# Modulation steps spread over the first four main GEMMs, the first tiles multiplied by contraction tile, and the last result finished by halves

**Profile.** How to read it: one execution, slowest core, us unless ns; L and a number is a source line. 1 busy time by engine, 2 the same in 40 slices (tenths; PEclk the granted TensorE clock), 3 DMA queues, 4 the chain that set the end, 5 groups by cost and what they waited for, 6 DMA issues and landing times.

```text
span 2013.8 us, 27763 instructions; the slowest of 8 cores (2000.6 to 2013.8 us)
## 1 busy us (share of the span) xinstructions
PE 1961.7 (97%) x9952; PEld 904.2 (45%) x9952; DVE 1523.7 (76%) x1127; ACT 1220.3 (61%) x1468; POOL 90.5 (4%) x135
## 2 busy tenths in 40 slices
PE   6989899999999999999999999999999999999997
PEld 2444444444444444444444444444444444444443
DVE  3526679889578976889588967897688958888862
ACT  4644565657765587547755776548755775445483
POOL 0011100000000000000000000000000000000000
PEclk9999999999999999999999999999999999999999
DMA  9998898665587648855786568764885568527575
GB/s 301 316 318 248 240 300 264 199 220 201 177 214 229 247 153 199 239 210 203 172 223 221 202 186 214 227 250 144 202 231 216 212 165 223 199 104 204 194 165 149
DMA packets 64997, 432.00 MB, mean 215 GB/s; under 512 B 8672, under 2 KB 8896, under 8 KB 15584
## 3 DMA queue, kind: packets, MB, share of 16 engines
q1 hardware_dynamic: 46224, 330.47, 48.8%
q0 software_dynamic: 17296, 97.64, 21.8%
q10 hardware_dynamic: 1344, 2.11, 0.4%
HBM read 340.94 MB, written 89.26 MB: 214 GB/s over the span
## 4 chain that ended last, share of the span: by engine, by line
PE 91%; DMA 4%; DVE 2%; issue 1%; ACT 1%; SPq 0%; POOL 0%; DVEq 0%; ACTq 0%; POOLq 0%
PE z L562 17%; PE z L564 17%; PE z L567 17%; PE w L562 13%; PE w L564 13%; PE w L567 13%; DMA TT<-wmod 1%; DMA YB<-wmod 1%; DVE YB L777 1%; DMA XR<-wmod 1%; PE w L584 1%; PE z L584 1%; DMA YB<-a 1%; PE w L614 0%; ACT OR L1155 0%
## 5 line engine op out<-in xcount | busy, mean ns | idle before, releaser
L562 PE MATMUL z<-OR,WR 128*128 128x512 bf16 x1664 | 632.6, 380 | 21.9 <-DVE OR L684 17.9
L564 PE MATMUL z<-OR,WR 128*128 128x512 bf16 x1664 | 632.4, 380 | 0.0
L562 PE MATMUL w<-OR,WR 128*128 128x512 bf16 x1280 | 486.4, 380 | 0.0
L564 PE MATMUL w<-OR,WR 128*128 128x512 bf16 x1280 | 485.9, 380 | 0.0
L567 PE MATMUL z<-OR,WR 128*128 128x512 bf16 x1664 | 427.4, 379 | 0.0
L567 PE MATMUL w<-OR,WR 128*128 128x512 bf16 x1280 | 328.5, 379 | 0.0
L562 PEld LDWEIGHTS z<-OR,WR 128*128 128x128 bf16 x1664 | 163.1, 98 | 223.2 <-issue 31.4
L567 PEld LDWEIGHTS z<-OR,WR 128*128 128x128 bf16 x1664 | 163.0, 98 | 196.8 <-issue 1.0
L564 PEld LDWEIGHTS z<-OR,WR 128*128 128x128 bf16 x1664 | 163.1, 98 | 193.4 <-issue 1.7
L562 PEld LDWEIGHTS w<-OR,WR 128*128 128x128 bf16 x1280 | 125.5, 98 | 153.8 <-issue 6.7
L567 PEld LDWEIGHTS w<-OR,WR 128*128 128x128 bf16 x1280 | 125.2, 98 | 151.2 <-issue 0.3
(11 more groups left out here) (173 smaller groups left out, 2041.5 us busy)
## 6 DMA issues: line engine op xcount, KB each, us to landing
WR<-ws_d SPq DMA_DIRECT2D x168, 1024.0 KB, 7.1
XA<-x SPq DMA_DIRECT2D x32, 1024.0 KB, 15.2
SQ<-xt SPq DMA_DIRECT2D x28, 1024.0 KB, 6.9
out<-XC SPq DMA_DIRECT2D x28, 1024.0 KB, 11.9
out<-XC POOLq DMA_DIRECT2D x28, 1024.0 KB, 14.5
XC<-x POOLq DMA_DIRECT2D x21, 1024.0 KB, 10.5
XR<-wmod POOLq DMA_DIRECT2D x28, 512.0 KB, 11.7
SS<-mr_d POOLq DMA_DIRECT2D x14, 1024.0 KB, 6.7
```

Source lines behind the costliest of these rows:

```text
L562: te.matmul(ps[:], WR[:, wslot, 0, kk, c], OR[:, oslot, 0, kk, :], start=(first and kk == 0), stop=False, skip_group_check=True)
L564: te.matmul(ps[:], WR[:, wslot, 0, kk, c], OR[:, oslot, 1, kk, :], start=False, stop=False, skip_group_check=True)
```

**Old kernel.**

| what | value |
|---|---|
| time, median of 3 runs (lowest to highest) | 2016.35 us (2015.83 to 2018.42) |
| the profiled execution's own time | 2015.58 us |
| its span, slowest core (all cores) | 2013.8 us (2000.6 to 2013.8) |
| TensorE (PE) busy | 1961.7 us, 97% |
| VectorE (DVE), ScalarE (ACT) busy | 1523.7 us (76%), 1220.3 us (61%) |
| PE waits for wmod tiles, all together | 17.2 us in 9 waits |
| PE's first wait, for the first low part | 17.9 us |
| moved by DMA | 432.00 MB, 215 GB/s on average |

**Reference program.**

```python
mod = (silu(c) @ wmod).reshape(16, 6, 1, -1)
sa, ca, ga, sb, cb, gb = mod[:, 0], ..., mod[:, 5]
ga = (2 * (ga >= 0) - 1) * maximum(abs(ga), 0.25)      # gb likewise
h = layernorm(x) * (1 + ca) + sa
h = h @ w_in.T + b_in
y = scan(state = sigmoid(a) * state + b * h)           # along the 4096 tokens
x = x + ga * (y @ w_out.T + b_out)
h = layernorm(x) * (1 + cb) + sb
x = x + gb * tanh(h @ weight @ aux_weight1 @ aux_weight2 + bias)
```

**Patch.**

- The 26 modulation steps of the preparation begin at product 4 instead of 2, two to a product (three in products 12 and 14), where there were 37; the other 24 lie in the main GEMMs n = 0 to 3 instead of 13 in n = 0 and 1. More buffers that are idle at the time (YB, XC) take their tiles, and ScalarE's evictions and VectorE's plus_one and clamp move with them.
- The first weight and operand tiles are loaded by halves, ahead of the three small vectors, and split row by row; products 0 and 1 run with the contraction tile kk as the outer loop, so that a row can be multiplied as soon as its parts are there (plain_by_rows).
- In the last GEMM the third quarter is scaled block by block right after its tanh (c21_last) and accumulated by halves (add_last), and the second quarter is scaled before it. Two weight stores (prep_out(1, 0) and (1, 1)) are issued between loads of x.

The arithmetic is the same. The list of md_evict calls that is interleaved with ScalarE's preparation is rearranged to the new numbering and is left out below.

```diff
-R_COUNT = [1, 1, 1, 2, 1, 2, 3, 2, 4, 2]
+R_COUNT = [0, 0, 1, 1, 0, 2, 2, 1, 3, 2]
...
-for _p in range(2, 8):
-    for _m in (1, 3):
-        MOD_P[_p, _m] = len(MOD_P)
-for _p in range(8, 16):
-    for _m in ((1, 2, 3), (0, 1, 3), (0, 1, 2, 3))[_p % 2 + (_p == 9)]:
+for _p in range(4, 16):
+    for _m in (1, 2, 3) if _p in (12, 14) else (1, 3):
         MOD_P[_p, _m] = len(MOD_P)
 MOD_O = {}
-for _n, _o, _m in [(0, 0, _m) for _m in range(1, 4)] + [(0, 1, _m) for _m in range(4)] + [
-        (1, 1, _m) for _m in range(4)] + [(1, 2, 0), (1, 2, 1)]:
+for _n, _o, _m in ([(0, 0, _m) for _m in range(1, 4)] + [(0, 1, _m) for _m in range(4)]
+                   + [(1, 1, _m) for _m in range(4)] + [(1, 2, 0), (1, 2, 1)]
+                   + [(2, 0, 2), (2, 0, 3)] + [(2, 1, _m) for _m in range(4)]
+                   + [(3, 1, _m) for _m in range(4)] + [(3, 2, 0)]):
...
-MU = [0, 1, 2] * 13 + [3, 4, 5, 6] + [0, 1, 2, 7, 8]
+              (1, 2): last_of([u for (n_, o_, m_), u in MOD_O.items() if n_ == 1]),
+              (2, 2): last_of([u for (n_, o_, m_), u in MOD_O.items() if n_ == 2]),
+              (3, 2): last_of([u for (n_, o_, m_), u in MOD_O.items() if n_ == 3])}
+
+
+MU = ([0, 1, 2] * 8 + [0, 1] + [5, 6, 3, 4, 2, 0, 1] + [7, 8, 9, 10, 0, 1]
+      + [3, 4, 5, 6, 11, 12] + [0, 1, 2])
...
-               for R, q in ((YB, 3), (YB, 1), (XC, 3)) for b in range(2)]
+               for R, q in ((YB, 3), (YB, 1), (XC, 3), (XC, 0), (YB, 2)) for b in range(2)]
...
             def xr_load(k):
 
                 if k == 0:
-                    sy.wait_ge(s_md, 48)
+                    sy.wait_ge(s_md, 39)
                 else:
                     sy.wait_ge(s_add, k)
+                if k == 1:
+                    sy.wait_ge(s_md, 47)
                 sy.dma_start(out=XR[:], in_=x_h[k, RES_Q[3]]).then_inc(s_xr, 16)
...
+            for i in range(2):
+                for h in range((2, 1)[i]):
+                    k = slice(2 * h, 2 * h + 2) if i == 0 else slice(0, 4)
+                    sy.dma_start(out=SV[:, R_SLOT[i], k], in_=a1_h[W_QUAD[i], :, k]
+                                 ).then_inc(s_wd[i][h], 16)
+                    sy.dma_start(out=YB[:, O_QUAD[i], k], in_=a2_h[O_QUAD[i], :, k]
+                                 ).then_inc(s_od[i][h], 16)
             sy.dma_start(out=vecs[:], in_=vec_h).then_inc(s_vec, 16)
             sy.dma_start(out=silc[:], in_=c_h).then_inc(s_vec, 16)
             sy.dma_start(out=sel[:], in_=sel_h).then_inc(s_vec, 16)
-            raw_load(0)
-            sy.dma_start(out=YB[:, 0], in_=a2_h[0]).then_inc(s_yq[0], 16)
-            raw_load(1)
-            sy.dma_start(out=YB[:, 2], in_=a2_h[2]).then_inc(s_yq[2], 16)
...
             def mod_load(u):
                 if u == 0:
                     gp.wait_ge(s_olo, 3)
-                if MU[u] in (3, 4, 5, 6):
-                    gp.wait_ge(s_plo, 14)
-                if MU[u] in (7, 8):
+                if u == 26:
+                    gp.wait_ge(s_pc, 7)
+                if u == 28:
+                    gp.wait_ge(s_pc, 8)
+                if u == 33:
                     gp.wait_ge(s_pc, 12)
+                if u == 35:
+                    gp.wait_ge(s_plo, 20)
+                if u in (39, 41, 43):
+                    gp.wait_ge(s_lo, {39: 11, 41: 12, 43: 13}[u])
+                if u == 45:
+                    gp.wait_ge(s_add, 1)
+                if u == 47:
+                    gp.wait_ge(s_su, 4)
...
-            for u in range(48):
+            def add_last(h):
+
+                gp.wait_ge(s_scl, 4 * NCH - 2 + 2 * h + 2)
+                gp.wait_ge(s_sto[RES_Q[2]], 16 * NCH)
+                gp.dma_start(out=out_h[NCH - 1, RES_Q[2], :, 2 * h:2 * h + 2],
+                             in_=XA[:, G3_PLACE[2], 2 * h:2 * h + 2],
+                             accum_op=ALU.add).then_inc(s_oac[G3_PLACE[2]], 16)
+
+            for u in range(39):
                 mod_load(u)
             for n, (t, k) in enumerate(SEQ):
+                if n == 1:
+                    for u in range(39, 43):
+                        mod_load(u)
+                if n == 2:
+                    for u in range(45, 48):
+                        mod_load(u)
                 if ln_early(n) is not None and n > 1:
                     spread(ln_early(n))
                 if t == 3:
                     if ln_ahead(n) is None:
-                        for i in range(3 if n == NG - 1 else 4):
+                        for i in range(2 if n == NG - 1 else 4):
                             add_out(n, i)
+                        if n == NG - 1:
+                            add_last(0)
+                            add_last(1)
                     else:
                         add_out(n, 0)
                         add_out(n, 1)
...
                 if t == 2:
                     for i in range(3):
                         add_x(n, i)
+                        if n == 1 and i == 0:
+                            mod_load(43)
+                            mod_load(44)
...
+            def plain_by_rows(p):
+
+                for kk in range(4):
+                    if kk < 3:
+                        te.wait_ge(s_wpl, 3 * p + kk + 1)
+                        te.wait_ge(s_opl, 3 * p + kk + 1)
+                    else:
+                        te.wait_ge(s_wlo, p + 1)
+                        te.wait_ge(s_olo, p + 1)
+                    for m in range(4):
+                        c = slice(m * 128, m * 128 + 128)
+                        te.matmul(Z[m][:], WR[:, p, 0, kk, c], OR[:, p, 0, kk, :],
+                                  start=(p == 0 and kk == 0), stop=False, skip_group_check=True)
+                        te.matmul(Z[m][:], WR[:, p, 0, kk, c], OR[:, p, 1, kk, :],
+                                  start=False, stop=False, skip_group_check=True)
+                        mm = te.matmul(Z[m][:], WR[:, p, 1, kk, c], OR[:, p, 0, kk, :],
+                                       start=False, stop=(kk == 3), skip_group_check=True)
+                        if kk == 3:
+                            mm.then_inc(s_mm, 1)
...
+            for p in range(2):
+                plain_by_rows(p)
             te.wait_ge(s_ones, 1)
             te.wait_ge(s_sil, 1)
             te.wait_ge(s_vec, 48)
-            for p in range(16):
+            for p in range(2, 16):
...
-                                te.wait_ge(s_ev, ev_cnt(0, EV11, 3))
+                                te.wait_ge(s_ev, ev_cnt(n - 1, EV11, 3))
                             mod_step(MOD_O[n, o, m])
                         if o == 2 and m == 1 and le is not None and n > 1:
                             te.wait_ge(s_ev, ev_cnt(n - 1, EV11, 3))
+                            if n == 2:
+                                mod_out(MOD_LAST_O[2, 2][1])
...
+            def w_lo_rows(i, kk):
+                if kk < 3:
+                    ve.wait_ge(s_wph, 3 * i + kk + 1)
+                else:
+                    ve.wait_ge(s_whi, i + 1)
+                ve.tensor_tensor(WR[:, W_SLOT[i], 1, kk], SV[:, R_SLOT[i], kk],
+                                 WR[:, W_SLOT[i], 0, kk],
+                                 ALU.subtract).then_inc(s_wlo if kk == 3 else s_wpl, 1)
+
+            def o_lo_rows(i, kk):
+                if kk < 3:
+                    ve.wait_ge(s_oph, 3 * i + kk + 1)
+                else:
+                    ve.wait_ge(s_ohi, i + 1)
+                ve.tensor_tensor(OR[:, O_SLOT[i], 1, kk], YB[:, O_QUAD[i], kk],
+                                 OR[:, O_SLOT[i], 0, kk],
+                                 ALU.subtract).then_inc(s_olo if kk == 3 else s_opl, 1)
...
-                    ve.wait_ge(s_md, 48)
+                    ve.wait_ge(s_md, 31)
...
-            w_lo(0)
-            o_lo(0)
-            w_lo(1)
-            o_lo(1)
+            for i, ks in ((0, (0, 1)), (0, (2, 3)), (1, (0, 1, 2, 3))):
+                for kk in ks:
+                    w_lo_rows(i, kk)
+                for kk in ks:
+                    o_lo_rows(i, kk)
...
-            ve.wait_ge(s_mde, 16)
-            plus_one(1)
             apply(0, 0)
             prep_lo(1, 2)
-            apply(0, 1)
             prep_lo(1, 3)
             prep_s(1, 1)
             prep_s(1, 2)
+            apply(0, 1)
+            prep_lo(1, 4)
+            ve.wait_ge(s_mde, 16)
+            plus_one(1)
             apply(0, 2)
-            prep_lo(1, 4)
-            apply(0, 3)
             w_lo(9)
             prep_lo(1, 5)
             prep_s(1, 3)
+            apply(0, 3)
...
                 if n == 2:
+                    ve.wait_ge(s_mde, 40)
+                    plus_one(4)
+                if n == 3:
                     ve.wait_ge(s_mde, 48)
-                    plus_one(4)
                     clamp(5)
...
+            def w_hi_rows(i, kk):
+                if kk == 0 or (i == 0 and kk == 2):
+                    sc.wait_ge(s_wd[i][kk // 2], 16)
+                sc.activation(WR[:, W_SLOT[i], 0, kk], SV[:, R_SLOT[i], kk],
```

(194 more changed lines are left out.)

**Outcome.** The edit saved 0.84% of the run time.

The kernel with the change took 2000.51 us (median), 2016.7 us before; the ratio is 0.9916, 95% interval 0.9896 to 0.9935, so it is 16.2 us faster. Some executions, here and in the experiments, had one die at a lower clock; all that follows compares undisturbed ones or undisturbed dies.

What follows compares the result with a forecast made beforehand. TensorE, busy 97% of the span, was taken to set the end, so only its idle time could be saved. Savings of 8, 20 and 4 us, less 9 us of new waits, gave 1993 us, range 1983 to 2005.

Steps and rivals of the forecast that it cites:

- The start, 8 us: Before the first matmul: loading and converting half tiles, ahead of the small loads, brings it from 17.88 to about 10 us.
- The preparation, 16 us of idle time and 4.5 of clock: From 100 to 250 us: TensorE's idling, mostly for modulation weights, and lowered clock shrink with eleven steps fewer; about 20 us saved.
- The end, 4 us: After the last accumulation's issue: accumulating by halves some 5 us sooner frees the last store from full queues, saving 4 us.
- Nine us of new waits before the first main GEMM: Before the first main GEMM: the same weight preparation must fit in some 35 us less, giving back 9 us.
- The other side, 2022 us: Main GEMMs: 24 modulation steps each wait about 1.2 us, costing 29 us, plus 9 us at their start; slower: 0.04.

**Why the prediction was right, and where it was not.**

The forecast was 1993 us (1983 to 2005) as a sum of three savings, 8 us at the start, 20 in the preparation and 4 at the end, less 9 us of new waits; the kernel took 2000.5. The direction and the range held; the gain was 16.2 us instead of 23.

**Main cause.** The change saves 6.8 us until the first matmul, 11.2 us of waits for wmod tiles and 6.2 us after the last multiplication (means of eight cores), and gives 9.7 us of waits back in one new stall in GEMM 1. The stall is due to the wmod tiles that are now loaded during GEMM 0: six of 512 KB are queued together some 38 us ahead of a small store, where the kernel before had two. With these six cut to an eighth, and nothing else changed (such a kernel leaves out that part of the modulation), it took 1986.6 us and the waits in GEMM 0 and 1 fell from 13.2 to 3.6 us. So the stall, with the lower clock behind it, costs 13.9 us. The store also goes out earlier than before the change (at 295 to 299 us instead of 319 to 332 on the eight cores), so the queues have less time to empty. How much of the stall that makes is open: with the old start put back alone the store went out 5 us later and the waits stayed (13.5 us).

**The start, 8 us.** Right in mechanism and nearly in size: 17.88 to 10.59 us on the cores shown, 7.3 us. But it counts only because the modulation was spread as well. With the new start alone the waits for wmod grew from 11.5 to 16.9 us and nothing was left; with the start taken out of the whole change the mean span grew by 5.3 us. The reasoning that the next tiles come before TensorE asks held on the core shown (on three others TensorE waited 0.6 to 1.2 us for a low part of the first products), and it was not carried on to the wmod tiles, which come through the same full queues.

**The preparation, 16 us of idle time and 4.5 of clock.** The waits did vanish, 17.2 to 0.4 us on the slowest cores, and the clock stayed at 1.00 from 100 to 250 us. The sum took the slowest core's waits; in the mean of the eight cores they were 11.5 us. The clock that was saved was lost again behind the new stall (0.70 and 0.59 in 303 to 318 us on the slowest core), so the 4.5 us did not reach the end.

**The end, 4 us.** 10.7 to 6.6 us on the cores shown, by the route that was forecast: the last accumulation is issued at 1982.12 instead of 1997.34 us, VectorE's last operation, which the last store waits for, starts 10 us behind it instead of 6, and the four stores of 256 KB land in 4.8 us instead of 8.9 (medians). In the mean of the cores it was 6.2 us.

**Nine us of new waits before the first main GEMM.** This is the step that failed: weight preparation that must fit in less time was to make TensorE wait ahead of GEMM 0. It had the size of the mean (9.7 us) by luck; the place and the mechanism were wrong. From the first matmul to 300 us TensorE waits 0.3 us for wmod tiles in the mean of the cores, and no other wait there is longer than 1.2 us. On the slowest core GEMM 1 costs 14.6 us of waits and the clock behind them. Between the slowest cores of the two kernels the start saves 7.3 us, the wmod waits 16.8 and the end 4.1, and the waits from 270 to 420 us grow by 12.4 (3.0 to 15.4); that is 15.8 us, and the span fell by 15.2. So of the 7 us that the gain fell short of the forecast, about half is this step (12.4 instead of 9), and most of the rest is the preparation (16.8 instead of 20), as its clock was lost again. What stalls is a chain: an 8 KB store that used to land in 3.6 us finds the queues at a share of 1.00 and takes 11.8; ScalarE, in program order, waits for it ahead of a modulation eviction; the load after it takes 10.5 instead of 6.2 us; and VectorE, in program order, has two operations that need it (the mean is subtracted and the result scaled) ahead of a low part that TensorE needs. Issuing the load from GpSimd took ScalarE out of the chain and changed nothing (2001.3 us), because VectorE's wait took over. Moving these two operations behind the low part as well gave 1991.1 us.

The Trainium skill, page "DMA: Bandwidth & Descriptors", section "Issuing engines are not separate DMA queues", says that transfers issued by ScalarE, SyncE and GpSimd run on the same 16 DMA engines and interleave. The trace agrees: on GpSimd's queue the same load landed in 9.9 us in the mean, on ScalarE's in 10.5.

**How the store became slow.** Its 8 KB are 512 pieces of 16 bytes. The DMA view of the kernel after, slowest core, 296.6 to 311 us, has them beside the large transfers (queue: packets, MB, share of 16 engines):

```profile
q1 hardware_dynamic: 449, 3.30, 93.8%
q10 hardware_dynamic: 528, 0.01, 2.1%
```

Cut into 128 pieces the same bytes landed in 7.5 us in the mean instead of 11.8, with no core above 8.1 (17.7 with 512 pieces). The Trainium skill, page "DMA: Bandwidth & Descriptors", section "Queues, rings and completion order", says that a DMA engine takes turns between its queues packet by packet. An estimate by that rule: 32 pieces on each of 16 DMA engines, each behind one packet of 7.35 KB (3.30 MB by 449) at 20.4 GB/s per engine (327 by 16), are 11.5 us on top of the 3.7 in quiet queues, and 8 pieces are 2.9 us. That makes 15.2 and 6.6 us in all; measured were 11.8 (13.9 on the core of this view) and 7.5 us. So the direction agrees and the size only roughly. That it is this rule, and not another cost of each piece, was not separated.

**The other side, 2022 us.** It needed every modulation step in the main GEMMs to wait for ScalarE or a load. In GEMMs 2 and 3 none does: from 333.44 us, when block product 3 of GEMM 1 starts, to 400 us TensorE has no wait, and from 400 to 1900 us 0.8 us in all, as before the change. What came were two long waits in GEMM 1 (8.4 and 5.1 us on the slowest core), not 24 short ones.

**What to carry to other kernels.**

A gain at the start of a stretch bound by DMA is kept only if something later asks the queues for less: look for the next wait on the same queues before adding it to a sum. When bulk loads are moved, look for a small DMA with a wait behind it in the new stretch, and for what stands behind that wait in each engine's order; moving one engine out of the way shows the next one.

**What the runs showed of the hardware.**

- An 8 KB store of 512 pieces landed in 2.6 to 5.5 us with empty queues and in 7.4 to 17.7 us behind full ones in the kernel after (up to 22.2 us in the runs made from it); as 128 pieces in 6.8 to 8.1 us behind full ones.
- On the slowest core of the kernel after, the first 14 matmuls stood 0.43 us apart (10.59 to 16.5 us) and the later ones 0.22; in the one before, the first eight did (17.88 to 21.24 us). Over the eight cores it was some 6 to 14 matmuls after and some 8 to 13 before, so the earlier first matmul did not bring a longer slow stretch with it.
- In the last stretch the two accumulations of 512 KB took 12.0 us to land (median), those of 1 MB 9.1 us: here the halves gain by the earlier issue, not by a shorter transfer.
